# Rotary halves exchanged by ScalarE, and the routing stage unrolled with its last batch reordered

## The edit

The query weights' second copy no longer holds exchanged and negated halves. It holds each pair of heads with the first halves of both heads in partitions 0 to 63 and the second halves in 64 to 127, and TensorE multiplies by this copy alone, two pairs to a bank, four banks in a batch, all ahead of the probability transposes. ScalarE writes the exchanged halves (the upper one negated) from PSUM to `qsw`, VectorE multiplies the bank by the cosine and `qsw` by the sine and adds the two. The keys' rotary weights are laid out in the same order. The routing loop is written out in Python, with no next batch in its last pass; there the places and the slot table come ahead of the shared expert's second half, and the table's ordering matmul ahead of its down product. The shared expert's inner width of 352 is cut into 128 + 128 + 96 in place of four times 88, and in the other passes the next logits stand between the shared expert's transposes and its down product.

```diff
@@ -43,7 +43,7 @@
 CE = 88
 JE = 2
 IA, IB = 112, 64
-JS = IS // CE
+SC = ((0, 128), (128, 256), (256, IS))
 GE = P // CAP
 NG = E // GE
 RING = 4
@@ -206,7 +206,8 @@
         wo = take(H * D).rearrange("p (h n) -> p h n", h=H)
 
         qcs = arena[:, wo_at:wo_at + H // 2 * S].rearrange("p (r t) -> p r t", r=H // 2)
-        qtmp = arena[:, wo_at + H // 2 * S:wo_at + (H // 2 + 4) * S].rearrange("p (u a t) -> p u a t", u=2, a=2)
+        qtmp = arena[:, wo_at + H // 2 * S:wo_at + (H // 2 + 4) * S].rearrange("p (u i t) -> p u i t", u=2, i=2)
+        qsw = arena[:, wo_at + (H // 2 + 4) * S:wo_at + (H // 2 + 8) * S].rearrange("p (u i t) -> p u i t", u=2, i=2)
 
         wqr = take(H * 2 * R, QC).rearrange("p (r a n) -> p r a n", r=H // 2, a=2)
         U = take(B * H * SK, QC).rearrange("p (b n) -> p b n", b=B)
@@ -282,7 +283,7 @@
         ring_da = [h[0:IA, GU:GU + GE * D].rearrange("p (j n) -> p j n", j=GE) for h in homes]
         ring_db = [h[:, GU + GE * D:GW].rearrange("p (j n) -> p j n", j=GE // 2) for h in homes]
         sgu = take(KD * 2 * IS).rearrange("p (a k i) -> p a k i", k=KD, a=2)
-        sdn = take(JS * D, CE).rearrange("p (j n) -> p j n", j=JS)
+        sdn = take(3 * D).rearrange("p (j n) -> p j n", j=3)
         gw = take(D, E)
         gwT = sb("gwT", [P, KD, E])
 
...
@@ -435,10 +437,9 @@
             po.tensor_tensor(rstd[:, 0:TB], ve[:, 0:TB], c("mhalf"), ALU.pow).then_inc(on("rstd0"), 1)
 
             po.wait_ge(on("wq_in"), 32)
-            half = wqr.rearrange("p r a (h i n) -> p r a h i n", h=2, i=2)
-            for h in range(2):
-                po.tensor_scalar(half[:, :, 1, h, 0, :], half[:, :, 0, h, 1, :], -1.0, 1.0, ALU.mult, ALU.mult).then_inc(on("wqr2"), 1)
-                po.tensor_copy(half[:, :, 1, h, 1, :], half[:, :, 0, h, 0, :]).then_inc(on("wqr2"), 1)
+            for i in range(2):
+                po.tensor_copy(wqr[:, :, 1, :].rearrange("p r (i h n) -> p r i h n", i=2, h=2)[:, :, i],
+                               wqr[:, :, 0, :].rearrange("p r (h i n) -> p r h i n", i=2, h=2)[:, :, :, i]).then_inc(on("wqr2"), 1)
 
             gather_rows(0, fg_d, 5, J1)
             gather_rows(1, fu_d, 0, J1)
@@ -633,11 +634,9 @@
             def rotary(b, first, last):
 
                 pe.wait_ge(on("a_qc"), b + 1)
-                for r in range(first, last):
-                    if r >= 4:
-                        pe.wait_ge(on("a_rope"), b * (H // 2) + (r - 3))
+                for k in range(first, last):
                     for i in range(2):
-                        ins = mm(bank(r % 4)[:, i * S:(i + 1) * S], wqr[:, r, i, :], qcT, start=True, stop=True)
+                        ins = mm(bank(k)[:, i * S:(i + 1) * S], wqr[:, 2 * k + i, 1, :], qcT, start=True, stop=True)
                     ins.then_inc(on("a_qp"), 1)
 
             def turn_probs(b, t):
...
@@ -707,9 +706,7 @@
                 for t in range(TB):
                     turn_probs(b, t)
                 outputs(b, 0)
-                if ahead:
-                    rotary(b + 1, 4, H // 2)
-                elif stop >= "B":
+                if not ahead and stop >= "B":
                     pe.wait_ge(on("wT_ev"), 2 * KD)
                     turn_tokens(0, 2)
                 outputs(b, 1)
@@ -718,12 +715,12 @@
             through(0, 1)
             latent(0)
             through(1, 2)
-            pe.wait_ge(on("wqr2"), 4)
-            rotary(0, 0, 4)
+            pe.wait_ge(on("wqr2"), 2)
+            rotary(0, 0, 2)
             through(2, 4)
-            rotary(0, 4, 6)
+            rotary(0, 2, 3)
             through(4, 6)
-            rotary(0, 6, 8)
+            rotary(0, 3, 4)
             through(6, 4 * B)
             pe.wait_ge(on("w_ev"), LAST_JOB)
             with pe.Fori(0, B - 1) as b:
...
@@ -839,25 +836,19 @@
                                      start=(k == 0), stop=(k == KD - 1))
                     ins.then_inc(on("d_lp"), 1)
 
-                turn("d", 0, 6, xnb)
-                logits(0)
-                with pe.Fori(0, B) as b:
-
-                    for t, outs in enumerate(((bank(4), bank(5)), (bank(7), PS[:, ds(b * 512, 512)]))):
-                        if t:
-                            pe.wait_ge(on("d_kept"), b + 1)
-                        for a in range(2):
-                            for k in range(KD):
-                                ins = mm(outs[a][:, 0:IS], xT[:, k, t * P:(t + 1) * P], sgu[:, a, k, :],
-                                         start=(k == 0), stop=(k == KD - 1))
-                        ins.then_inc(on("d_sgp"), 1)
-
-                    pe.wait_ge(on("d_sub"), b + 1)
-                    turn("d", b + 1, 6, xnb)
-                    logits(b + 1)
+                def shared_in(b, t):
+                    if t:
+                        pe.wait_ge(on("d_kept"), b + 1)
+                    gate = bank(4) if t == 0 else bank(7) if b < B - 1 else bank(6)
+                    for a, o in enumerate((gate, bank(b) if t and b < B - 1 else bank(5))):
+                        for k in range(KD):
+                            ins = mm(o[:, 0:IS], xT[:, k, t * P:(t + 1) * P], sgu[:, a, k, :],
+                                     start=(k == 0), stop=(k == KD - 1))
+                    ins.then_inc(on("d_sgp"), 1)
+
+                def positions(b):
 
                     pe.wait_ge(on("d_sel"), b * TB + TB)
-                    pe.wait_ge(on("d_ssg"), b * TB + TB)
                     pe.wait_ge(on("d_acc"), b + 1)
                     for t in range(TB):
                         mm(bank(7)[:, t * E:(t + 1) * E], beforeb[:, :], selb[:, t, :], start=True, stop=False)
@@ -865,18 +856,21 @@
                             mm(bank(7)[:, t * E:(t + 1) * E], onesb[:, :], selb[:, 0, :], start=False, stop=False)
                         ins = mm(bank(7)[:, t * E:(t + 1) * E], onesb[:, :], earlier[:, :], start=False, stop=True)
                     ins.then_inc(on("d_posp"), 1)
-                    for t in range(TB):
-                        pe.wait_ge(on("d_sh"), b * TB + (t + 1))
-                        for j in range(JS):
-                            ins = pe.transpose(bank(4 + t)[0:CE, j * P:(j + 1) * P], sh[:, t, j * CE:(j + 1) * CE], ident)
-                        ins.then_inc(on("d_shTp"), 1)
-
-                    for t in range(TB):
-                        pe.wait_ge(on("d_shT"), b * TB + (t + 1))
-                        for j in range(JS):
-                            ins = mm(PS[:, ds(b * 512 + t * D, D)], shT[:, t, j, :], sdn[:, j, :],
-                                     start=(j == 0 and t == 0), stop=False, skip_group_check=True)
-                        ins.then_inc(on("d_shd"), 1)
+
+                def shared_turn(b, t):
+                    pe.wait_ge(on("d_sh"), b * TB + (t + 1))
+                    for j, (lo, hi) in enumerate(SC):
+                        ins = pe.transpose(bank(4 + t)[0:hi - lo, j * P:(j + 1) * P], sh[:, t, lo:hi], ident)
+                    ins.then_inc(on("d_shTp"), 1)
+
+                def shared_out(b, t):
+                    pe.wait_ge(on("d_shT"), b * TB + (t + 1))
+                    for j, (lo, hi) in enumerate(SC):
+                        ins = mm(bank(b)[:, t * D:(t + 1) * D], shT[0:hi - lo, t, j, :], sdn[0:hi - lo, j, :],
+                                 start=(j == 0 and t == 0), stop=False, skip_group_check=True)
+                    ins.then_inc(on("d_shd"), 1)
+
+                def slot_info(b):
                     pe.wait_ge(on("d_D"), b + 1)
                     pe.wait_ge(on("d_rt"), b + 1)
                     for g in range(NG):
@@ -885,6 +879,38 @@
                                      Rt[:, t, g, :], start=(t == 0), stop=(t == TB - 1))
                     ins.then_inc(on("d_info"), 1)
 
+                turn("d", 0, 6, xnb)
+                logits(0)
+                for b in range(B - 1):
+                    for t in range(TB):
+                        shared_in(b, t)
+                    pe.wait_ge(on("d_sub"), b + 1)
+                    turn("d", b + 1, 6, xnb)
+                    pe.wait_ge(on("d_ssg"), b * TB + TB)
+                    positions(b)
+                    for t in range(TB):
+                        shared_turn(b, t)
+                    logits(b + 1)
+                    for t in range(TB):
+                        shared_out(b, t)
+                    slot_info(b)
+
+                last = B - 1
+                shared_in(last, 0)
+                pe.wait_ge(on("d_kept"), B)
+                positions(last)
+                pe.wait_ge(on("d_sub"), B)
+                pe.wait_ge(on("d_sh"), last * TB + 1)
+                shared_in(last, 1)
+                slot_info(last)
+                shared_turn(last, 0)
+                pe.wait_ge(on("d_kept"), B + 1)
+                mm(bank(7)[:, 0:NG * RC], regroupb[:, :], kept[:, :, :].rearrange("p g r -> p (g r)"),
+                   start=True, stop=True).then_inc(on("d_order"), 1)
+                shared_out(last, 0)
```

(123 more changed lines are left out.)

## The computation

```python
# L0 attention: latent queries and keys, rotary part beside the plain part
q_rope = _rope((q_c @ W_qr).reshape(b, lq, H, R).transpose(0, 2, 1, 3), lq)
k_rope = _rope(kv_c @ W_kr, lk)
#   _rope: concat([x1 * cos - x2 * sin, x1 * sin + x2 * cos]), x1 and x2 the halves of the last axis
scores = (einsum('bhqd,bkhd->bhqk', q_nope, k_nope) + einsum('bhqr,bkr->bhqk', q_rope, k_rope)) * scale
attn = softmax(where(good, scores, NEG))            # good: a window on seg_id
x = x + (attn @ v) @ W_o
x = x + fp8_ffn(layernorm(x))                        # L0 feed-forward, width 704
x = x + cross_attention(layernorm(x), ctx, mask)     # L1 attention
# L1 feed-forward, on h = layernorm(x)
scores = softmax(h @ gate_w.T); topk_w, topk_i = top_k(scores, 6)
pos = place of each (token, expert) among those of its expert, in order of tokens; valid = pos < 32
routed = sum over k of topk_w * valid * expert[topk_i](h)     # silu(h @ w_gate) * (h @ w_up) @ w_down
x = x + routed + (silu(h @ sw_gate) * (h @ sw_up)) @ sw_down  # the shared expert
```

## Where the time went without the edit

| | before |
|---|---|
| median of 3 runs | 447.25 us (445.5 to 454.2) |
| the profiled execution, its own time | 447.58 us |
| its span | 445.6 us |
| TensorE matmul busy | 363.1 us (81%) |
| TensorE weight load busy | 256.8 us (58%) |
| VectorE busy | 292.4 us (66%) |
| ScalarE busy | 162.6 us (37%) |
| GpSimd busy | 106.6 us (24%) |

### Its profile

How to read it: one execution, slowest core, us unless ns; L and a number is a source line. 1 busy time by engine, 2 the same in 40 slices (tenths; PEclk the granted TensorE clock), 3 DMA queues, 4 the chain that set the end, 5 groups by cost and what they waited for, 6 DMA issues and landing times.

```text
span 445.6 us, 7041 instructions
## 1 busy us (share of the span) xinstructions
PE 363.1 (81%) x2508; PEld 256.8 (58%) x2511; DVE 292.4 (66%) x670; ACT 162.6 (37%) x302; POOL 106.6 (24%) x161
## 2 busy tenths in 40 slices
PE   4689999897998967754457778999959999999686
PEld 2655657776867756432235566766745555665354
DVE  1599977787778684899999775665561444443233
ACT  2464274603312066354544612433323222222130
POOL 2457508693540000000001012122132121111000
PEclk9998999899999988955765555999987999999899
DMA  8995003000000000499960060000002999999942
GB/s 189 300 262 126 14 1 77 1 0 0 0 0 0 2 0 1 128 287 255 252 157 0 1 194 26 24 24 24 0 22 59 332 293 297 274 254 257 258 109 94
DMA packets 43402, 51.17 MB, mean 115 GB/s; under 512 B 6258, under 2 KB 40978, under 8 KB 43154
## 3 DMA queue, kind: packets, MB, share of 16 engines
q1 hardware_dynamic: 41761, 47.17, 41.6%
q0 software_dynamic: 1616, 3.68, 3.3%
HBM read 48.73 MB, written 2.10 MB: 114 GB/s over the span
## 4 chain that ended last, share of the span: by engine, by line
PE 59%; DVE 25%; issue 7%; ACT 3%; DMA 3%; SPq 1%; DVEq 1%
PE PS L892 11%; PE PS L918 5%; PE PS L653 5%; PE PS L851 5%; PE PS L640 4%; PE PS L877 3%; PE PS L612 3%; PE PS L697 2%; PE PS L691 2%; DMA x<-in_x 2%; DVE arena L1333 2%; PE PS L936 2%; PE PS L940 2%; PE PS L780 2%; DVE arena L1454 2%
## 5 line engine op out<-in xcount | busy, mean ns | idle before, releaser
L892 PE MATMUL PS<-arena 128*128 128x256 bf16 x432 | 54.4, 279 | 0.0
L892 PEld LDWEIGHTS PS<-arena 128*128 128x128 bf16 x432 | 43.2, 100 | 5.8 <-issue 0.4
L477 POOL TENSOR_TENSOR rstd<-ve,cst 128x2 f32 x12 | 8.8, 740 | 141.0 <-DVE ve L1201 141.0
L1588 DVE TENSOR_SCALAR arena<-PS,wslot 128x256 f32<-128x256 f32 x16 | 7.7, 483 | 41.9 <-PE PS L940 41.9
L506 POOL DMA_INDIRECT arena<-xn_scratch,toki x17 | 17.5, 1031 | 62.7 <-PE PS L902 54.6
L653 PE MATMUL PS<-arena 128*128 (+1 forms) x128 | 32.4, 411 | 0.0
L640 PE MATMUL PS<-arena 96*128 96x256 f32 x128 | 29.7, 384 | 1.4 <-ACT arena L998 1.4
L653 PEld LDWEIGHTS PS<-arena 128*128 128x128 f32 x128 | 26.5, 211 | 4.1
L958 ACT COPY arena<-PS 128x512 f32<-128x512 f32 (+3 forms) x34 | 18.7, 554 | 26.1 <-PE PS L612 12.9
L640 PEld LDWEIGHTS PS<-arena 96*128 96x128 f32 x128 | 23.8, 190 | 6.8 <-ACT arena L998 2.7
L1285 DVE TENSOR_TENSOR arena<-PS,cst 128x512 f32<-128x512 f32 x32 | 21.7, 687 | 8.1 <-PE PS L640 6.0
(11 more groups left out here) (268 smaller groups left out, 809.3 us busy)
## 6 DMA issues: line engine op xcount, KB each, us to landing
arena<-in_L_ffn_w_gate SPq DMA_DIRECT2D x12, 704.0 KB, 10.8
arena<-in_L_ffn_w_up SPq DMA_DIRECT2D x12, 704.0 KB, 12.4
arena<-in_L_ffn_w_down SPq DMA_DIRECT2D x12, 448.0 KB, 11.7
arena<-in_L_ffn_w_down SPq DMA_DIRECT2D x24, 128.0 KB, 10.3
slot<-in_L_ffn_w_gate SPq DMA_DIRECT2D x4, 704.0 KB, 11.6
slot<-in_L_ffn_w_up SPq DMA_DIRECT2D x4, 704.0 KB, 12.9
arena<-in_L_xattn_W_o SPq DMA_DIRECT2D x1, 2048.0 KB, 17.3
slot<-in_L_ffn_w_down SPq DMA_DIRECT2D x4, 448.0 KB, 12.2
```

Source lines behind the costliest of these rows:

```text
L892: ins = mm(PS[:, n * D:(n + 1) * D], DT[:, u, n * P:(n + 1) * P], ysp[:, u, q, :], start=False, stop=False, skip_group_check=True)
```

## A guess before measuring

The prediction took TensorE to bound the kernel in attention around the rotary. Attention's 13 us and routing's 9 us summed to 22 us off 447 us, giving 425 us, range 417 to 434.

## Measured

New time over old: 0.9541, so faster.

| | before | after |
|---|---|---|
| median of 4 runs | 449.5 us (445.5 to 454.2) | 427.44 us (425.77 to 429.8) |
| ratio, with its 95% interval | | 0.9541 (0.9436 to 0.9647) |
| span of the profiled execution | 445.6 us | 426.4 us |
| TensorE matmul busy | 363.1 us | 346.9 us |
| VectorE busy | 292.4 us | 288.6 us |

The account below looks back on a forecast made before the run.

Parts of the forecast that it names:

- 9 us for routing: Routing: 4 us from three batches and about 5 us from the last batch, together 9 us less.
- 13 for the rotary: Attention: each head pair multiplied once by its weights instead of twice, 128 records become 64; about 13 us less.
- 3.46 us off the chain: Attention, three loop passes: the later half of the next batch's rotary leaves the chain between two outputs, 3.46 us each.
- 3 us off the first batch: Attention, first batch: half of its quarter of the 29.7 us of rotary goes, some 3 us on the chain.
- its other side: Attention: the exchange becomes the chain, each of four batches loses 6 us, 449 us; within 2% 0.06, slower 0.02.
- 33 us for VectorE's 48 operations: Rotary on VectorE, beside the chain: 48 operations of 512 columns at 687 ns each, about 33 us, replacing 40 us.
- as forecast (19): Rotary on ScalarE, beside the chain: 32 copies, at most 587 ns each, about 19 us, 4.7 us in a batch.
- VectorE's rotation ends about when the outputs do: Attention: VectorE's rotation, 12 operations and some 8 us, was taken to end about when the outputs do.
- 5 us forecast: Routing, last batch: down product (3.72 us) goes behind the gather's request, nonexistent batch's logits (1.10 us) go; about 5 us.
- 1.3 us forecast: Routing, each of three batches: smaller down product, and logits cover the wait for the copy; about 1.3 us, 4 us together.
- 0.93 forecast: Routing, shared expert's down product: four chunks become three, so 0.93 of 3.72 us goes.
- The experts keep their time.: Experts, behind routing: their time was forecast to stay the same.

## Looking back

### Why the prediction was right in its sum, and where its steps missed

**The main cause.** The kernel became 22 us faster (449.5 to 427.44 us) because work left TensorE's chain in two places, and the two gains add up. With only the routing loop changed it took 436.82 us beside 450.36, 13.5 us less: in its last batch the shared expert's down product went beside the gather of the tokens and the logits of a batch that doesn't exist went away, and every batch's product shrank. With only the rotary changed it took 442.26 us, 8.1 us less: TensorE's rotary product halved and no longer stands between the two outputs of a batch. The prediction had 9 us for routing and 13 for the rotary, 22 in all. That its sum held is luck: each of the two terms was off by some 5 us, in opposite ways, and one error cancelled the other.

**The step that was mis-sized: rotary, 13 us forecast, 8.1 measured.** The prediction took 3.46 us off the chain in each of the three passes of attention that work ahead for the next batch, and 3 us off the first batch. TensorE's rotary did halve, 29.7 to 15.4 us. But of the three passes, each from one batch's first scores to the next batch's, only the first gave the whole: they took 26.52, 26.95 and 27.60 us in the changed kernel's trace where they took 30.00, 28.51 and 28.44 before, which is 3.48, 1.56 and 0.84 us less. The first batch gave nothing: from its first rotary product to its first scores the changed kernel took 21.15 us, the one before 21.10. (Its scores did begin 1.8 us earlier, but that lead was there when the rotary began: 32 matmuls ahead of it took 3.67 us at a granted clock of 1.00, and 5.36 at 0.68 before. With the rotary alone they took 5.36 too.) Three things that the prediction left out, or kept for its other side, took the rest:

- *TensorE's clock, some 3.4 us in this trace.* The prediction took it for granted that transposes and outputs keep their length. In the second and third pass they took 9.5 us, where they took 7.8 before (11.3 less the 3.46 of the rotary between them): 1.7 us twice, of 4.5 that were missing. The granted clock over them was 0.82, part of the stretch at half clock (1.2 GHz), and 1.00 before; in the first pass it fell in both kernels. TensorE had stood idle twice just ahead, 0.54 and 1.95 us in the second pass, waiting for VectorE's softmax. With 1.7 us of repeated rotary products put into that gap the clock stayed at 1.00 in all three passes, and the same 40 matmuls took 8.0 us in place of 9.5. So work in the gap keeps the clock up. What the chip grants by activity is what the Trainium skill says in "TensorE: Matmul & The Clock Gate", section "What's actually happening": the throttled state is the default, and activity releases it; that run agrees, 0.82 to 1.00 with more work in the gap. The length of the waits alone doesn't decide it, though. With waits of 0.2 and 1.58 us the clock fell in the third pass of the changed kernel and stayed at 1.00 in that of the kernel before. In the four traces that have the new rotary and leave the gap open the clock fell in 9 of 12 passes, in the two with the old rotary in 3 of 6. What else sets it stays open.
- *VectorE's other work, some 1.1 us.* In the third pass TensorE waited 1.47 us for VectorE's normalised tokens of the next batch, where it had waited 0.52; in the second its waits for VectorE added up to 0.1 us more than before.
- *The exchange behind GpSimd, in the first batch.* The prediction named this only as the way to the other side, at 6 us in each batch. TensorE was busy 3.0 us less in the stretch from the first rotary product to the first scores (20.1 to 17.1), as forecast, but now waited 2.72 and 0.36 us in it. VectorE's first sine multiplication took 4.16 us in place of 0.68 while GpSimd multiplied the down weights beside it; ScalarE's next exchange waited for that rotation, 5.95 us, and behind the exchange in ScalarE's program stand the copies that TensorE waits for. In the kernel before, GpSimd's multiplication held an add of VectorE's as long (3.47 us in place of 0.41), but no copy of ScalarE's stood behind it and TensorE didn't wait. When GpSimd's multiplication was moved, the sine multiplication fell to 0.68 us, an operation of 8 columns took 3.15 us instead, and TensorE's first wait was 0.97 us. Whether that gained time isn't shown: the stretch took 19.40 us, and without the move between 19.28 and 22.68 in four traces with the new rotary. The Trainium skill has the collision in "SBUF — State Buffer", section "Who interferes with whom": a VectorE instruction with two SBUF inputs contends with a GpSimd instruction that reads SBUF. The trace agrees as to the sine multiplication (4.16 beside 0.68 us), and the cosine multiplication, which reads PSUM, had a mean of 680 ns (687 before).

**VectorE and ScalarE.** The forecast of 33 us for VectorE's 48 operations came out at 37.3; one of the 32 that read SBUF alone took 4.16 us, three others 1.03 in place of 0.69. Such waits beside GpSimd are no more than before: the 32 adds of the old rotation took 18.5 us, where 0.41 us each would be 13.1. ScalarE's exchange cost 18.7 us, as forecast (19). That VectorE's rotation ends about when the outputs do was right within 1.1 us, on either side. In the second pass of the changed kernel its last add ended at 113.9 us and the outputs at 115.6. But where the clock stayed up, the exchange did become the chain: TensorE waited behind the outputs for VectorE's last add, 1.10 us in the first pass with only the rotary changed, 1.09 and 0.42 us in the first two with the gap filled.

**Routing: 9 us forecast, 11.7 in the traces up to the experts, 13.5 alone.** The last batch was sized right: 15.0 to 9.5 us up to the gather's request, for the 5 us forecast. The other batches gave more than the 1.3 us forecast, 2.15 each in the two middle ones. The down product gave 0.90 us (3.72 to 2.82 by TensorE's records), for 0.93 forecast. The rest, not counted, is that places and transposes now stand between the turning and the logits, so that TensorE no longer waits 0.68 us in each batch for the copy of the turned tokens, and that the chunks' transposes are six in place of eight. With the routing alone changed the stretch took 13.1 us less, not 11.7; there the first batch's 16 gating products took 5.91 us and in the changed kernel 7.42, and they run partly below full clock in every one of these traces (6.89 us before).

**"The experts keep their time."** Nearly, by two effects that the prediction did not see. The first group took 5.7 us in place of 8.3, because the down product now runs beside the gather and the clock stays at 1.00 (0.67 in that group before). With the down product put back ahead of the gather the request came 3.9 us later and the first group took 7.4 us at 0.76. But the whole stage shrank by 1.0 us only: at its end TensorE waits for something that the profile doesn't name (4.5 us after, with matmuls at half clock behind the waits), at the point where the program waits for a group's weights. Whether it is their arrival that sets the end was not tried.

### What to carry to other kernels

Work taken off an engine is not only time: ask what its clock will be in the stretch that is left, and put off-path work (here the down product) into a wait that starts a matmul-heavy stage. Look up in the timeline what GpSimd does beside VectorE's operations on SBUF, and then what stands behind them: beside the same GpSimd operation TensorE waited for nothing while only VectorE's adds hung on it, and up to 3.1 us when an exchange of ScalarE's with other copies behind it did. Expect a moved operation to collide with its next neighbour. When a forecast holds in its sum, check its terms apart: here two errors of about 5 us hid each other.

### What was not expected of the hardware

- TensorE's clock fell to half after waits of 0.20 and 1.58 us with 1.1 us of transposes between them in the third pass of the changed kernel, and stayed at full after waits of 0.21 and 1.58 us in the same place of the kernel before. With the second wait at 0.90 us or less and none of the first it stayed at full in all three passes: 8.0 against 9.5 us for the same 40 matmuls.
- A VectorE operation on 88 x 8 elements, 0.17 us in the changed kernel, took 3.15 us beside GpSimd's multiplication, about as long as one of 512 columns had waited.
